# A graph network on one core: the table copy on SP from the first phase, weights prepared early, and Pool's row gathers with a lead of eleven sets

## The chip, the core and the metric

The kernel runs on one core of a Trainium2 chip as one program. Its metric is device time in microseconds. Five engines run their own instruction streams and meet through semaphores: TensorE (PE), VectorE (DVE), ScalarE (ACT), GpSimd (POOL) and SyncE (SP). Transfers are issued by an engine's sequencer (in rows `SPq`, `ACTq`) and carried out by 16 DMA engines.

## The reference

The graph has N = 50000 nodes with D = 256 features, and E = 50000 edges `src -> dst`, sorted by `dst`.

```python
h = relu(layernorm(x))                       # rows of 256
x = x + segment_sum(edge_weight[:, None] * h[src], dst)
h = relu(layernorm(x))
h = relu(gatv2(h, W1l, W1r, a1, b1, heads=4, ch=128, concat=True))
x = x + gatv2(h, W2l, W2r, a2, b2, heads=1, ch=256, concat=False)

def gatv2(x, Wl, Wr, att, bias, ...):        # self loops are added: N + E edges
    xl, xr = x @ Wl, x @ Wr
    e = att . leaky_relu(xl[src] + xr[dst], 0.2)       # per head
    alpha = softmax of e over the edges with the same dst
    return segment_sum(alpha * xl[src], dst) + bias
```

## The kernel before

The program is a row of phases, each a function with its own block and buffers; a barrier of all engines ends each. In the profiled execution they lie, in us from the span's start: `constants` and small loads 0 to 15, `order_edges` (L226) 15 to 39, `edge_columns` (L462) 39 to 91, `weighted_scatter` (L623, buffers `l_...`) 91 to 1520, `node_projections` (L1022, `np_...`) 1520 to 2745, `edge_softmax` (L1247, `ed_...`) 2751 to 3752, `join_tiles` (L1534) 3761 to 3798, `node_hidden` (L1766, `np_...` again) 3799 to 5221, `edge_softmax` for the second layer 5225 to 5895, `join_tiles`, and `node_output` 5960 to 6517.

**The order in a loop** is made by `pipeline` (L38). Each engine gets a list of (lag, step). In beat `b` it does each step for tile `b − lag`. The first `longest lag + unroll` beats and the last ones are written out; between them stands a hardware loop whose body holds `unroll` beats. `wait_count` (L68) waits for a semaphore; `settle` (L75) adds one to a semaphore of its own between a wait and what follows it. `unroll` is U = 4 in the scatter phase and GROUP_UNROLL = 48 in the edge phases.

**The copy.** `x1` begins as a copy of `x` (in rows both carry the name `x`; a copy is `x<-in_x_dram` at L223). `copy_chunks` (L217) issues some of its 126 chunks of 400 KB, and chunk `i` waits for chunk `i − 3`. ACT issues 8 of them in `order_edges` and 14 + 4 in `edge_columns`; SP issues the last 100 at the start of `weighted_scatter`, ahead of its loads of first and last destinations.

**The scatter.** 392 tiles of 128 edges go in 98 sets of M = 4 tiles. For a set DVE copies the source indices (`stage`, L812) and the columns, Pool gathers 4 × 128 rows of `x` by indirect DMA (`gather`, L929), DVE takes row statistics, ACT normalises, PE adds up edges with an equal destination inside the set, ACT drains the sums (`drain`, L730), DVE computes the destination indices (`index`, L851), and Pool adds the sums into `x1` by an indirect DMA that accumulates (`scatter`, L938). The first scatter waits for the whole copy, scatter `n` for the landing of scatter `n − 1`. Pool's list is `[(6, scatter), (1, gather)]`: five sets, 20 gathers, are issued ahead of the first scatter. `index` of set `n` waits for the landing of scatter `n − 4`, as buffers go round in fours.

**The weights.** `node_projections` loads W1l and W1r (four loads of 256 KB on SP, L1072) ahead of its first rows (`np_x`, L1079); DVE folds the attention vector into further columns and splits the weights into a rounded part and a rest (`split_weights`, L961), and PE waits for that. `node_hidden` does the same for W2l and W2r with eight loads of 128 KB (L1805), ahead of its rows (`np_l`, L1812).

**The edge phases.** 49 groups of G = 8 tiles. SP's list for a tile is `[(0, load_rows), (0, load), (21, store)]`, the last two once a group. `load` brings the rank rows of the group (`ed_rows`, 8 × 128 ranks for every partition, L1305) and flags; DVE compares them with a lane number (`ed_pick`, L1406) for PE's selection matrix. `load_rows` brings for each tile the 128 rows of `xr` that begin at the rank of its first edge (`ed_xe`, L1330); that start is read into a register of SP:

```python
for j in range(4):
    first = sp.value_load(k["begin"][0:1, bass.ds(t.n + j, 1)], min_val=0, max_val=k["n"])
    sp.dma_start(xe_rows[c % 3][:, j].rearrange("p b w -> p (b w)"),
                 xe[bass.ds(first, P), :]).then_inc(xe_in[c % 3], 16)
```

In the trace the loaded value is a TENSOR_LOAD and its bounds a FUSED_REGOPS and a SEQ_ASSERT, all at L1329. Pool gathers the rows of `xl` by source (L1351), one indirect DMA a tile.

Of the kernel before, what the change touches and what calls it, by code (L numbers as in the profile page):

```python
# [176 lines left out]
def constants(nc, k):  # L177

    with ExitStack() as ctx:
# [4 lines left out]

        @block.gpsimd
# [40 lines left out]
def order_edges(nc, k, lists, ordered):  # L226
# [13 lines left out]
    with ExitStack() as ctx:  # L240
# [9 lines left out]
        with nc.Block() as block:  # L250
            @block.sync
            def _(sp):
                for to, a in zip(ordered, lists):
# [12 lines left out]
            @block.scalar  # L266
            def _(act):
                copy_chunks(k, act, 0, 8)
# [193 lines left out]
def edge_columns(nc, k, src, dst, weight, tables, x, x1):  # L462
# [9 lines left out]
    with ExitStack() as ctx:  # L472
# [47 lines left out]
        @block.sync  # L520
        def _(sp):
            sp.wait_ge(padded, 4 * NC + 1)
            for to, frm in loads:
                sp.dma_start(to, frm, allow_slow_non_contiguous=True).then_inc(loaded, 16)

        @block.scalar
        def _(act):
            copy_chunks(k, act, 8, 14)
# [9 lines left out]
            copy_chunks(k, act, 22, 4)  # L538
# [84 lines left out]
def weighted_scatter(nc, k, x, x1, firsts_d, lasts_d, lastv, rowv, pads):  # L623
# [6 lines left out]
    T, U = k["t"], 4  # L630
    assert T % M == 0
    SETS = T // M
    at_block = [P * i * (i + 1) // 2 for i in range(M + 1)]
# [5 lines left out]
    with ExitStack() as ctx:  # L639
        ph = Phase(nc, ctx, "l0")  # L640
        cols = [ph.sb(f"cols{q}", [P, M, 4]) for q in range(U)]
        gidx = [ph.sb(f"gidx{q}", [P, M], I32) for q in range(U)]
        xd = [ph.sb(f"xd{q}", [P, M, D]) for q in range(U)]
# [17 lines left out]
        counts, some, ones = ph.sb("counts", [P, NH]), ph.sb("some", [P, NH]), ph.sb("ones", [P, P])  # L661
        totals = [ph.sb(f"totals{q}", [P, NC, P]) for q in range(2)]
        last, empty, gap = ph.sb("last", [P, NH]), ph.sb("empty", [P, NH]), ph.sb("gap", [P, NH])
        placed = [ph.sb(f"placed{q}", [P, NH]) for q in range(2)]
# [3 lines left out]
        differ = ph.sb("differ", [k["h1"], 2, 512])  # L668
# [5 lines left out]
        gathered, added = ph.sems("gathered", U), ph.sem("added")  # L674
# [9 lines left out]
        def _(sp):  # L684
            copy_chunks(k, sp, 26, k["x1_copies"])
# [26 lines left out]
        def _(act):  # L712
            def deviation(t):
                act.wait_ge(s["moments"], t.n + 1)
                wait_count(act, s["inverse"], t.n - U + 1)
                nc.scalar.activation(sd[t.slot][:], mv[t.slot][:, :, 1], ACT.Sqrt,  # L716
                                     bias=k["eps"][:, 0:1]).then_inc(s["root"], 1)

            def normalise(t):
                act.wait_ge(s["shift"], t.n + 1)  # L720
                wait_count(act, s["acc_ready"], t.n - 1)
                for i in range(M):
                    ins = nc.scalar.activation(hd[t.slot % 2][:, i, :], xd[t.slot][:, i, :], ACT.Relu,  # L723
                                               bias=nm[t.slot][:, i:i + 1], scale=rs[t.slot][:, i:i + 1])
                ins.then_inc(s["normed"], 1)

            def drain(t):
                act.wait_ge(s["acc_ready"], t.n + 1)
                wait_count(act, added, 16 * M * (t.n - U + 1))
                nc.scalar.copy(sums[t.slot][:], acc[t.slot % 2][:].rearrange("p (i d) -> p i d", i=M)  # L730
                               ).then_inc(s["sums_ready"], 1)

            pipeline(act, SETS, U, [(5, drain), (4, normalise), (3, deviation)])

        @block.tensor
        def _(pe):
            def row_of(t):
# [3 lines left out]
                for i in range(M):  # L741
                    ins = nc.tensor.transpose(row[t.slot % 2][:, i * P:(i + 1) * P],
                                              cols[t.slot][:, i, 0:1].to_broadcast([P, P]), k["ident"][:])
                ins.then_inc(s["row_ready"], 1)

            def total(t):

                c, a, h = t.slot, acc[t.slot % 2], hd[t.slot % 2]
# [19 lines left out]
            pipeline(pe, SETS, U, [(1, row_of), (5, total), (3, histogram)])  # L768
# [21 lines left out]
        def _(dve):  # L790
# [6 lines left out]
            nc.vector.memset(k["lastidx"][:], SKIP).then_inc(s["padded"], 1)  # L797

            def hot(t):
# [3 lines left out]
                for i in range(M):  # L803
                    nc.vector.tensor_scalar(at_lo[c][:, i, :], k["steps"][:, 0:P], cols[t.slot][:, i, 2:3], None,
                                            ALU.is_equal)
                    ins = nc.vector.tensor_scalar(at_hi[c][:, i, :], k["steps"][:, 0:NH], cols[t.slot][:, i, 3:4],
# [3 lines left out]
            def stage(t):  # L810
                wait_count(dve, gathered[t.slot], 16 * M * t.u)
                nc.vector.tensor_copy(gidx[t.slot][:], k["ci"][:, bass.ds(M * t.n, M), 1]).then_inc(s["gidx_ready"], 1)  # L812
                wait_count(dve, s["sidx_ready"], t.n - U + 1)
                wait_count(dve, s["row_ready"], t.n - U + 1)
                nc.vector.tensor_copy(cols[t.slot][:], k["li"][:, bass.ds(M * t.n, M), :]
# [1347 lines left out]
```

## Time and profile before

| what | value |
|---|---|
| three timed runs | 6524.10, 6513.02, 6526.28 us; median 6524.1 |
| profiled execution | 6519.34 us; span 6517.6 us |
| mean granted clock of TensorE | 0.874 |
| busy share PE / PEld / DVE / ACT / POOL | 71 / 60 / 77 / 59 / 59% |
| DMA | 1365.57 MB, mean 210 GB/s |

The share of an engine is a mean over phases with different limits, so the page's forty slices come first:

```profile
PE   2256565666999999888888869999999967772000
DVE  4266666665888888799989868999899887885666
POOL 1388888883333333344444358888888776665776
DMA  6644444455666666599999855555555488887998
```

Each digit is the busy share of 163 us in tenths. The scatter phase is slices 1 to 9 (Pool at 8), the projections 10 to 16 (PE at 9), the first edge phase 18 to 23 (DMA and DVE), the hidden layer 24 to 31 (PE), the second edge phase 33 to 36, the output 37 to 40 (DMA).

### The profile page before, as it was taken

The page shows a single profiled execution, that of the slowest core. Times are in us where ns is not written, and L with a number is a line of the kernel's source. Part 1 is how long each engine was busy: PE and PEld are TensorE (multiplying, and loading weights), DVE is VectorE, ACT ScalarE, POOL GpSimd, SP SyncE. Part 2 cuts the span into 40 slices and gives each one's busy share as a digit, 9 for nine tenths or more (in the row PEclk, how much of TensorE's full clock was granted, in tenths as well). Part 3 has the DMA queues.
Part 4 walks back from the last instruction along what each step waited for, and adds up shares of the span by engine and source line. Part 5 has one row for each costly group of instructions (what it writes and reads, how often), then busy time and mean ns, then how long its engine had stood idle before and what let it go on. Part 6 is the DMA issues. An engine that isn't in the chain of part 4 may idle for free. (4 is left out here: it accounts for less than half of the span.)

```text
span 6517.6 us, 128522 instructions
## 1 busy us (share of the span) xinstructions
PE 4656.5 (71%) x25998; PEld 3897.6 (60%) x25998; DVE 5022.4 (77%) x20950; ACT 3850.8 (59%) x10322; POOL 3872.8 (59%) x3946
## 2 busy tenths in 40 slices
PE   2256565666999999888888869999999967772000
PEld 1144444446999999844444459999999944441000
DVE  4266666665888888799989868999899887885666
ACT  0022222224777777688989958888888834442333
POOL 1388888883333333344444358888888776665776
PEclk9577777778999999999999979999999988996555
DMA  6644444455666666599999855555555488887998
GB/s 210 184 81 81 80 82 80 81 81 139 213 215 216 218 217 217 208 330 332 332 323 342 305 176 200 199 192 180 187 182 175 149 251 249 250 261 242 327 316 277
DMA packets 689264, 1365.57 MB, mean 210 GB/s; under 512 B 104740, under 2 KB 315133, under 8 KB 688872
## 3 DMA queue, kind: packets, MB, share of 16 engines
q1 hardware_dynamic: 448536, 799.43, 37.4%
q0 software_dynamic: 226656, 500.50, 27.7%
q10 hardware_dynamic: 13744, 62.56, 2.6%
q14 instruction: 280, 2.29, 0.1%
q8 instruction: 48, 0.79, 0.1%
HBM read 862.14 MB, written 623.75 MB: 228 GB/s over the span
## 5 line engine op out<-in xcount | busy, mean ns | idle before, releaser
L1351 POOL DMA_INDIRECT ed_gl<-xl,ed_idx x784 | 824.8, 1052 | 756.0 <-ACT ed_v L1378 459.8
L1957 PE MATMUL np_op<-np_w_part,np_hTa 128*128 128x258 f32 x6256 | 1042.8, 289 | 49.9 <-DVE np_lr L1861 49.5
L1527 PE MATMUL ed_spread<-ed_xe,ed_pick 128*128 128x258 f32 x2352 | 752.2, 431 | 365.5 <-DVE ed_pick L1406 325.9
L1957 PEld LDWEIGHTS np_op<-np_w_part,np_hTa 128*128 128x128 f32 x6256 | 858.9, 190 | 76.4 <-issue 75.9
L1527 PEld LDWEIGHTS ed_spread<-ed_xe,ed_pick 128*128 128x128 f32 x2352 | 412.6, 200 | 770.9 <-DVE ed_pick L1406 559.4
L1010 POOL DMA_INDIRECT xr<-np_lr,np_at x391 | 383.6, 981 | 819.5 <-ACT np_lr L1199 788.5
L1238 PE MATMUL np_lp<-np_w_part,np_hTa 128*128 128x344 f32 x3128 | 777.9, 332 | 0.0
L947 POOL DMA_INDIRECT x<-l_sums,l_sidx x392 | 618.0, 1577 | 259.9 <-issue 229.1
L1362 ACT ACTIVATE ed_ab<-ed_g 128x512 f32<-128x512 f32 (+1 forms) x784 | 410.3, 523 | 492.6 <-DVE ed_g L1414 478.2
L716 ACT ACTIVATE l_sd<-l_mv,kept_eps 128x4 f32<-128x4 f32 x98 | 29.1, 297 | 1037.6 <-DVE l_mv L866 1037.6
L1424 DVE CUSTOM_DVE_ANT_0 ed_ab<-ed_ab,kept_a,ed_g 128x128 f32<-128x128 f32 (+1 forms) x1960 | 635.5, 363 | 0.0
L1957 PE MATMUL np_op<-np_w_part,np_hTb 128*128 128x258 f32 x3128 | 627.6, 282 | 0.0
L754 PE MATMUL l_acc<-l_hd,l_same 128*128 128x256 f32 x1960 | 606.0, 481 | 18.8 <-ACT l_hd L723 18.8
L754 PEld LDWEIGHTS l_acc<-l_hd,l_same 128*128 128x128 f32 x1960 | 491.8, 257 | 115.1 <-ACT l_hd L723 21.1
L1238 PEld LDWEIGHTS np_lp<-np_w_part,np_hTa 128*128 128x128 f32 x3128 | 524.9, 189 | 0.0
L934 POOL DMA_INDIRECT l_xd<-in_x_dram,l_gidx x392 | 414.3, 1057 | 172.7 <-issue 118.9
L1901 ACT ACTIVATE np_hT<-np_hp,kept_b 128x128 f32<-128x128 f32 x1564 | 431.6, 336 | 140.2 <-DVE np_hTb L1851 137.5
L1238 PE MATMUL np_lp<-np_w_part,np_hTb 128*128 128x344 f32 x1564 | 501.4, 321 | 0.0
L1378 ACT ACTIVATE ed_v<-ed_gl,ed_p 128x128 f32<-128x128 f32 x1568 | 495.4, 387 | 0.9 <-PE ed_acc L1516 0.6
L1737 POOL DMA_INDIRECT np_agg<-oute,np_at x391 | 422.9, 1082 | 120.2 <-POOL np_at L1727 60.3
L1737 POOL DMA_INDIRECT out_agg<-oute,out_at x391 | 392.1, 1003 | 164.3 <-issue 106.6
L1892 ACT ACTIVATE np_scaled<-np_agg,np_fac 128x128 f32<-128x128 f32 x1564 | 487.1, 364 | 3.6 <-DVE np_mix L1842 2.4
(282 smaller groups left out, 12730.8 us busy)
## 6 DMA issues: line engine op xcount, KB each, us to landing
oute<-ed_out SPq DMA_DIRECT2D x49, 2080.0 KB
ed_xe<-xr SPq DMA_DIRECT2D x392, 258.0 KB
xl<-np_lr SPq DMA_DIRECT2D x65, 1548.0 KB
np_l<-xl SPq DMA_DIRECT2D x65, 1536.0 KB
ed_xe<-xr SPq DMA_DIRECT2D x392, 129.0 KB
oute<-ed_out SPq DMA_DIRECT2D x49, 1032.0 KB
xl<-np_lr SPq DMA_DIRECT2D x65, 774.0 KB
np_x<-x SPq DMA_DIRECT2D x65, 768.0 KB
```

The source lines that it names most:

```text
L754: ins = nc.tensor.matmul(a[:, j * D:(j + 1) * D], same[c][:, at_block[i] + j * P:at_block[i] + (j + 1) * P], h[:, i, :], start=(i == j), s ...
L934: pool.indirect_dma_start(xd[t.slot][:, i, :], None, x, bass.IndirectOffsetOnAxis(gidx[t.slot][:, i:i + 1], 0), bounds_check=k["n"] - 1).t ...
L947: pool.indirect_dma_start(x1, bass.IndirectOffsetOnAxis(sidx[t.slot][:, i:i + 1], 0), sums[t.slot][:, i, :], None, bounds_check=k["n"] + M ...
L1238: ins = nc.tensor.matmul(out, h[:, c * P:(c + 1) * P], w_parts[part][:, c].rearrange("p i f -> p (i f)")[:, i * B:(i + 1) * B], start=(n = ...
L1351: pool.indirect_dma_start(gl[t.slot % U][:].rearrange("p b w -> p (b w)"), None, xl, bass.IndirectOffsetOnAxis(idx[S.q][:, S.j:S.j + 1], 0 ...
L1378: ins = nc.scalar.activation(v[t.slot % 2][:, h * C:(h + 1) * C], flat(gl[t.slot % U])[:, h * C:(h + 1) * C], ACT.Copy, scale=p[S.q][:, h ...
L1424: ins = nc.vector.tensor_tensor_reduce(a[:, h * C:(h + 1) * C], a[:, h * C:(h + 1) * C], att[:, h * C:(h + 1) * C], 1.0, b[:, F + h:F + h ...
L1527: ins = nc.tensor.matmul(spread[t.slot % 2][:, b, 0:WB], pick[t.slot % 3][:], xe_rows[c % 3][:, t.slot % 4, b, :], start=True, stop=True)
L1737: pool.indirect_dma_start(b["agg"][S.q][0:p, j, :], None, oute, bass.IndirectOffsetOnAxis(b["at"][S.q][0:p, j:j + 1], 0), bounds_check=k[" ...
L1892: ins = nc.scalar.activation(scaled[:, h * C:(h + 1) * C], b["agg"][S.q][:, j, h * C:(h + 1) * C], ACT.Copy, scale=b["fac"][S.q][:, 0, j, ...
L1901: ins = nc.scalar.activation(hT[:, q * P:(q + 1) * P], hp[c][:, q * P:(q + 1) * P], ACT.Relu, bias=k["b1"][:, q:q + 1])
L1957: ins = nc.tensor.matmul(op[q][:, i, 0:G + 2], h[:, c * P:(c + 1) * P], w_parts[part][:, c, i, :], start=(n == 0), stop=(n == 3 * KC - 1))
```

## The change

1. **Copy.** SP issues all 126 chunks: 6 in `constants`, 3 in the block of small loads, 11 behind the loads of `order_edges`, 26 behind those of `edge_columns`, and the last 80 in `weighted_scatter`. ACT's copies go.
2. **Scatter phase.** Pool's program is written out for all 98 sets, with no loop and no `settle`. Before scatter `n` stand all gathers up to tile `4 × (n + lead)`, where the lead falls evenly from 11 sets to 5 over 93 sets. There are 12 buffers for gathered rows and indices instead of 4. The other engines' loops get 12 beats a body, and their lags grow by 8, except for the index copy. Several small buffers of the end share memory with the row buffers.
3. **Weights.** A class `Weights` loads and splits. W1 is loaded by ACT at the start of `weighted_scatter` and split by DVE there ahead of its first index copy; W2 is loaded by SP in the first `join_tiles`, behind its loads of row ends, and split by DVE there behind `pd` (L1609). `node_projections` and `node_hidden` begin without either.
4. **Edge phases.** The rank rows are loaded a group ahead, the first ones before the loop. Four start values are read by one call without the runtime bounds check.

```diff
 # order_edges / edge_columns / weighted_scatter, SP
+                copy_chunks(k, sp, 9, 11)
...
+            copy_chunks(k, sp, 20, 26)
...
-            copy_chunks(k, sp, 26, k["x1_copies"])
+            copy_chunks(k, sp, 46, k["x1_copies"])
 # weighted_scatter, ACT and DVE
+            w.load(act)
...
-            pipeline(act, SETS, U, [(5, drain), (4, normalise), (3, deviation)])
+            pipeline(act, SETS, X, [(L + 5, drain), (L + 4, normalise), (L + 3, deviation)])
...
             nc.vector.memset(k["lastidx"][:], SKIP).then_inc(s["padded"], 1)
+            w.split(nc, dve)
...
-            pipeline(dve, SETS, U, [(4, inverse), (0, stage), (3, offset), (4, shift), (2, match), (3, index), (2, hot),
-                                    (3, statistics), (3, moments)])
+            pipeline(dve, SETS, X, [(L + 4, inverse), (0, stage), (L, stage_columns), (L + 3, offset), (L + 4, shift),
+                                    (L + 2, match), (L + 3, index), (L + 2, hot), (L + 3, statistics),
+                                    (L + 3, moments)])
 # weighted_scatter, Pool (U, X = 4, 12; L, AHEAD, KEPT = 8, 11, 5)
-            pipeline(pool, SETS, U, [(6, scatter), (1, gather)])
+            done = 0
+            for n in range(SETS):
+                ahead = AHEAD - (AHEAD - KEPT) * n / (SETS - KEPT)
+                upto = min(T, int(M * (n + ahead)))
+                while done < upto:
+                    gather(done)
+                    done += 1
+                if n == 0:
                     for i, copied in enumerate(k["x1_copied"]):
                         pool.wait_ge(copied, 16 * ((k["x1_copies"] - i + 2) // 3))
+                scatter(n)
 # edge_softmax, SP
-                wait_count(sp, s["same_ready"], S.start - 5 * G)
-                settle(sp, k["passed"]["sp"])
-                sp.dma_start(rows[r][:], ranks_d[bass.ds(S.start * P, G * P)].partition_broadcast(P)
-                             ).then_inc(rows_in[r], 16)
+                r = (t.slot // G + 1) % 6
+                if not (t.static and t.n + G >= T):
+                    wait_count(sp, s["same_ready"], S.start - 4 * G)
+                    settle(sp, k["passed"]["sp"])
+                    sp.dma_start(rows[r][:], ranks_d[bass.ds((S.start + G) * P, G * P)].partition_broadcast(P)
+                                 ).then_inc(rows_in[r], 16)
...
-                for j in range(4):
-                    first = sp.value_load(k["begin"][0:1, bass.ds(t.n + j, 1)], min_val=0, max_val=k["n"])
+                _, firsts = nc.values_load_multi_w_load_instructions(
+                    k["begin"][0:1, bass.ds(t.n, 4)], engines=[mybir.EngineType.SP], min_val=0, max_val=k["n"],
+                    skip_runtime_bounds_check_because="a rank is the number of nodes before a node, at most n")
+                for j, first in enumerate(firsts):
...
+            sp.dma_start(rows[0][:], ranks_d[0:G * P].partition_broadcast(P)).then_inc(rows_in[0], 16)
             pipeline(sp, T, UN, [(0, load_rows), (0, opening(load)), (21, closing(store))])
 # join_tiles, SP and DVE
+            if w:
+                w.load(sp)
+                sp.wait_ge(w.loaded, w.loads)
...
             nc.vector.tensor_tensor(pd[:], pj[:], ends[:, :, F:F + H], ALU.mult).then_inc(s["pd_ready"], 1)
+            if w:
+                w.split(nc, dve)
```

`Weights.load` and `Weights.split` do what `split_weights` and the loads at L1072 and L1805 did: the same loads, and on DVE the same products, casts and differences, with one wait fewer on the way.

## Rows read from the trace of the kernel before

In a timeline row the columns are: start in us, length in us, engine (SPq is SP's sequencer), line, operation, out<-in, count of equal instructions taken together, and in brackets the idle time before it and what ended it.

**Rows 1.** table of stretches: start:end and length, engines, PEclk, DMA share, GB/s

```profile
652.00:815.00 163.00, 94.77 (x350) 74.98 (x349) 107.13 (x443) 42.33 (x78) 132.51 (x101) 0.77 0.49 80
...
3423.00:3586.00 163.00, 137.94 (x435) 74.67 (x436) 153.60 (x792) 150.29 (x409) 71.48 (x76) 0.98 0.96 343
...
5280.00:5400.00 120.00, 91.64 (x339) 60.68 (x338) 104.65 (x443) 54.23 (x160) 80.32 (x85) 0.94 0.94 275
...
5400.00:5520.00 120.00, 88.05 (x305) 60.67 (x305) 94.52 (x397) 48.82 (x143) 74.41 (x80) 0.87 0.84 244
```

**Rows 2.** timeline of SP in order: start us, length us, queue, line, issue, count

```profile
51.51 0.26 SPq L524 DMA_DIRECT2D cols_raw_prv<-ordered_dst  x1
...
91.11 152.83 SPq L223 DMA_DIRECT2D x<-in_x_dram  x100
...
95.47 26.52 SPq L223 DMA_DIRECT2D x<-in_x_dram  x15
...
160.93 39.04 SPq L223 DMA_DIRECT2D x<-in_x_dram  x27
```

**Rows 3.** the page's costliest groups, then the timeline of Pool

```profile
L947 POOL DMA_INDIRECT x<-l_sums,l_sidx x392 | 618.0, 1577 | 259.9 <-issue 229.1
...
120.38 1.02 POOL L934 DMA_INDIRECT l_xd<-in_x_dram,l_gidx  x1 [0.30 <-issue]
...
250.18 1.64 POOL L947 DMA_INDIRECT x<-l_sums,l_sidx  x1 [128.77 <-issue]
```

**Rows 4.** timelines of Pool, DVE and ACT, two sets of the scatter's steady part

```profile
710.09 1.55 POOL L947 DMA_INDIRECT x<-l_sums,l_sidx  x1 [0.30 <-issue]
...
713.89 0.17 DVE L851 TENSOR_TENSOR l_sidx<-l_off,l_cols 128x4 int32<-128x4 f32 x1 [3.81 <-DMA x<-l_sums,l_sidx]
...
717.39 1.62 POOL L947 DMA_INDIRECT x<-l_sums,l_sidx  x1 [0.30 <-issue]
...
730.33 1.63 POOL L947 DMA_INDIRECT x<-l_sums,l_sidx  x1 [0.30 <-issue]
...
731.02 0.99 ACT L730 COPY l_sums<-l_acc 128x1024 f32<-128x1024 f32 x1
```

**Rows 5.** timelines of SP and DVE, start of the node projections

```profile
1522.44 1.31 SPq L1079 DMA_DIRECT2D np_x<-x  x3
...
1526.58 0.29 DVE L975 CUSTOM_DVE_ANT_0 np_junk<-np_w,kept_a 128x128 f32<-128x128 f32 x1 [27.48 <-DMA np_w<-in_L_gnn_W1r_dram]
...
1533.99 0.42 DVE L1106 BATCH_NORM_STATS2 np_st<-np_x 128x6 f32<-128x256 f32 x1
```

**Rows 6.** timeline of DVE, first join and start of the hidden layer

```profile
3787.43 0.17 DVE L1612 TENSOR_TENSOR join_denp<-join_den,join_fac 128x16 f32<-128x16 f32 x1 [15.67 <-PE join_carried L1667]
...
3822.51 0.18 DVE L1682 TENSOR_TENSOR np_met<-np_agg,kept_neg 128x24 f32<-128x24 f32 x1 [5.95 <-DMA np_agg<-oute,np_at]
```

**Rows 7.** waits (total us, times, longest), edge softmax 1 (two), then 2

```profile
DVE ed_pick L1406 <- DMA ed_rows<-ranks: 34.4, 29, 3.8
...
DVE ed_p L1464 <- issue: 20.0, 5, 4.1
...
DVE ed_pick L1406 <- DMA ed_rows<-ranks: 75.4, 39, 4.6
...
SPq L77 <- ACT ed_out L1387: 23.8, 12, 10.1
```

**Rows 8.** timeline of SP, one group of edge softmax 2

```profile
5541.69 0.33 SPq L1305 DMA_DIRECT2D ed_rows<-ranks  x1
...
5554.89 0.43 SPq L1305 DMA_DIRECT2D ed_rows<-ranks  x1
```

**Rows 9.** one line's instructions on SP: ns min/median/max, first and last start

```profile
L1329 SPq FUSED_REGOPS  x1360: 42/152/183, 2751.4 to 5870.6; - x195
...
L1329 SPq TENSOR_LOAD <-kept_begin x784: 262/275/1676, 2750.9 to 5870.3; - x196
```

**Rows 10.** timeline of DVE, start of edge softmax 1

```profile
2762.38 0.48 DVE L1406 TENSOR_SCALAR ed_pick<-ed_rows,kept_place 128x128 f32<-128x128 bf16 x2 [9.79 <-DMA ed_rows<-ranks]
```

More of the change, by code:

```diff
@@ L641, in weighted_scatter @@
         cols = [ph.sb(f"cols{q}", [P, M, 4]) for q in range(U)]
-        gidx = [ph.sb(f"gidx{q}", [P, M], I32) for q in range(U)]
-        xd = [ph.sb(f"xd{q}", [P, M, D]) for q in range(U)]
+        gidx = [ph.sb(f"gidx{q}", [P, M], I32) for q in range(X)]
+        rows_in = ph.sb("xd", [P, X, M * D])
+        xd = [rows_in[:, q, :].rearrange("p (m d) -> p m d", m=M) for q in range(X)]
+        late = [rows_in[:, 3 + q // 2, q % 2 * 512:q % 2 * 512 + 512] for q in range(10)]
         hd = [ph.sb(f"hd{q}", [P, M, D]) for q in range(2)]
@@ L660, in weighted_scatter @@
         at_hi = [ph.sb(f"at_hi{q}", [P, M, NH], BF16) for q in range(2)]
[L661 to L664, printed above, removed]
+        ones = ph.sb("ones", [P, P])
+        counts, some, last, empty, gap = [a[:, 0:NH] for a in late[0:5]]
+        placed = [a[:, 0:NH] for a in late[5:7]]
+        totals = [a.rearrange("p (c l) -> p c l", c=NC) for a in late[7:9]]
         place_t = [ph.sb(f"place_t{q}", [P, NC, P], I32) for q in range(2)]
@@ L729, in drain @@
                 wait_count(act, added, 16 * M * (t.n - U + 1))
-                nc.scalar.copy(sums[t.slot][:], acc[t.slot % 2][:].rearrange("p (i d) -> p i d", i=M)
+                nc.scalar.copy(sums[t.slot % U][:], acc[t.slot % 2][:].rearrange("p (i d) -> p i d", i=M)
                                ).then_inc(s["sums_ready"], 1)
-            pipeline(act, SETS, U, [(5, drain), (4, normalise), (3, deviation)])
+            pipeline(act, SETS, X, [(L + 5, drain), (L + 4, normalise), (L + 3, deviation)])
+            act.wait_ge(w.loaded, w.loads)
         @block.tensor
@@ L938, in scatter, with gather @@
-            def scatter(t):
-                if t.static and t.n == 0:
+            def gather(tile):
+                n, i = divmod(tile, M)
+                c = n % X
+                if i == 0:
+                    pool.wait_ge(s["gidx_ready"], n + 1)
+                    wait_count(pool, s["normed"], n - X + 1)
+                pool.indirect_dma_start(xd[c][:, i, :], None, x, bass.IndirectOffsetOnAxis(gidx[c][:, i:i + 1], 0),
+                                        bounds_check=k["n"] - 1).then_inc(gathered[c], 16)
@@ L1035, in node_projections @@
         ph = Phase(nc, ctx, "np1")
-        w_sb = ph.sb("w", [P, KC, 2 * F])
-        w_parts = [ph.sb(f"w_part{i}", [P, KC, 2, F + H], F32R) for i in range(2)]
         B = 2 * (F + H) // 3
@@ L1069, in _ @@
         def _(sp):
-            for i, w in enumerate((wl, wr)):
-                for c in range(KC):
-                    sp.dma_start(w_sb[:, c, i * F:(i + 1) * F], w[c * P:(c + 1) * P, :]).then_inc(s["weights"], 16)
             def load(t):
@@ L1094, in _ @@
         def _(dve):
-            dve.wait_ge(s["weights"], 16 * 2 * KC)
-            n = split_weights(nc, dve, w_sb, [a[:, :, :, 0:F] for a in w_parts],
-                              [fold] + [a[:, :, :, F:F + H] for a in w_parts], k["a1"], H, junk, s["order"])
-            dve.wait_ge(s["order"], n)
-            nc.vector.memset(junk[:, 0:1], 0.0).then_inc(s["split"], 1)
             def statistics(t):
@@ L1563, in join_tiles @@
         s = {n: ph.sem(n) for n in names}
+        w = Weights(ph, *weights) if weights else None
         block = ctx.enter_context(nc.Block())
@@ L1802, in _ @@
         def _(sp):
-            for i, w in enumerate((w2l, w2r)):
-                for c in range(KC):
-                    sp.dma_start(w_sb[:, c, i * G:(i + 1) * G], w[c * P:(c + 1) * P, :]).then_inc(s["weights"], 16)
             def load(t):
@@ L2102, in gnn @@
         k["x1_chunks"].append((x1[N:N + M * P, :], x[0:M * P, :]))
-        with ExitStack() as early:
+        halves = lambda st, name, K, W: [st.enter_context(nc.sbuf_tensor(f"{name}{i}", [P, K // P, 2, W], F32R))
+                                         for i in range(2)]
+        with ExitStack() as first, ExitStack() as early:
+            w1 = halves(first, "w1_part", D, F1 + H)
             sb = lambda name, shape, dt=F32: early.enter_context(nc.sbuf_tensor(f"early_{name}", shape, dt))
```

185 lines of the change are left out of this document (91 added, 94 removed).

## Prediction

> **What bounds the kernel now.** I read the table of stretches first, because the share of busy time hides that each phase has its own limit. In the weighted scatter the only engine near full is Pool: 132.51 us busy of 163, in 101 instructions, with DMA at 0.49 [rows 1]. There the reader is to see that nearly every Pool instruction is an indirect DMA and that the idle part is a fixed 0.30 us between them [rows 4]. In the first edge softmax DMA stands at 0.96 with DVE and ACT at 150 and more of 163; in the second one DMA is at 0.94 in one stretch and 0.84 in the next, and no engine is above 105 of 120 [rows 1], so something that these columns don't count sets its pace. I then read the waits of both edge stretches [rows 7], and the issue list of SP for one group of the second [rows 8]. The two projection phases and the output phase are not touched in their steady part; only their starts are.
>
> All terms below are against the profiled execution, 6519.3 us with a span of 6517.6. The median of the three timed runs is 6524.1, which is 4.8 above; I carry the difference over to that.
>
> **1. The copy.** Alone, 27 chunks are issued in a stretch of 40 us, 1.48 each; with 20 row gathers of Pool beside them 15 chunks take 26.52 us [rows 2]. So a gather costs the copy (26.52 − 15 × 1.48) / 20 = 0.22 us. Check: 100 × 1.48 + 20 × 0.24 = 152.8, the length of SP's run of 100 from 91.11 [rows 2]. After the change SP has 46 chunks behind it when the scatter phase starts, in place of 26. Its 26 chunks of the edge-column phase begin after its last column load at 51.51 and need 26 × 1.48 = 38.5 us, to 90.3, just short of the 91.11 at which the scatter phase's copy starts today [rows 2]. I take 94 as the start, as flag stores share the DMA (91 to 96). Then 80 × 1.48 = 118.4, 44 gathers × 0.22 = 9.7, and 1 MB of weights, 2.5 chunks or 3.8: SP's run ends at 226 instead of 91.11 + 152.83 = 243.9, and the first scatter, 6.2 us behind that end now [rows 2, 3], comes at 232 instead of 250.2: **−18** (−5 if the small loads are held up by the copy, −30 if the 46 are all done and the phase starts at 91 with gathers free). The 44 gathers are 44 × (1.02 + 0.30) = 58 us of Pool [rows 3]. They begin behind DVE's weight split, which I put some 17 us into the phase (weights landing beside the copy, then part 3's 7.4), so they end near 170 and the copy hides both; 60 us of cover are left.
>
> **2. Pool's lead.** Before, 20 of 392 gathers are issued ahead of the first scatter: Pool waits 128.77 us behind the twentieth at 120.38 [rows 3]. Now 44 are. The distance between two sets is 12.94 us (717.39 to 730.33, [rows 4]), in it four scatters of 1.577 + 0.30 [rows 3, 4], so a gather occupies (12.94 − 7.51) / 4 = 1.36. Pool is full, so each gather moved under the copy goes out of the path: 24 × 1.36 = **−32.7** (0 if something else holds the set at 12.9). Is anything late next? Scatter n waits for the landing of n−1; DVE sees a scatter of 710.09 landed at 713.89, 2.2 us behind its end [rows 4], and with three gathers (4 us) between two sets that stays hidden. The chain behind it ends with the sums at 731.02 + 0.99 [rows 4], and the set that needs them is due two periods after 730.33, near 756: 24 us of slack. At the end nothing is left to gather and each set waits for the landing of the one before; that is so today and stays. Writing Pool out removes only loop branches, whose cost in the rows is nil (0.30 everywhere): 0.
>
> Here the Trainium skill speaks against the change. DVE's loop body in this phase grows from 4 beats to 12, and in the edge phases, whose body is 48 tiles, DVE waits for "issue" about once a pass, 4.0 us each (20.0 us in 5, [rows 7]). "Runtime: NRT & Kernel Launch", section Instruction fetch mechanics, says that a taken branch whose target has left the fetched pages stalls the engine; by it DVE would stall some 4 us at each of 6 passes here. By the slack above that is 0; by the rule with the slack gone it would be +24.
>
> **3. First weights.** Their load and split leave the start of the node projections. There DVE first waits 27.48 us for them, to 1526.58, and the first row statistics stand at 1533.99; the rows are requested at 1522.44 behind four weight loads [rows 5]. Without those the rows are requested 1.9 us earlier, near 1520.5; the last weight load, issued just ahead of 1522.44, was seen landed at 1526.58, so a load takes some 4 to 5 us, and statistics begin at 1525.5: **−8.5** (0 to −13, the whole way from 1520.5). PE, which sets this phase's pace, starts behind them.
>
> **4. Second weights.** Eight loads (1 MB) now stand beside the head gathers of the join: **+1.5** (0 to +3; 1 MB is 3.8 us by the copy's pitch). DVE's split, of the same size as the first one's 1533.99 − 1526.58 = 7.4 us [rows 5], fits into its idle 15.67 us before 3787.43 [rows 6], if the weights are in by then. In the hidden-layer phase DVE's first wait that counts is for gathered heads, until 3822.51 [rows 6], and these share DMA with the same 1 MB, 3.8 us, which now goes out of their way: **−3.5** (0 to −6).
>
> **5. Rank rows a group ahead.** DVE stands 29 times, 34.4 us in all, for rank rows in the first edge phase and 39 times, 75.4 us, in the second [rows 7]. The load is now issued with its own group; a group earlier it has 13 us more in the second phase [rows 8] and as much at least in the first. In the first phase DMA is at 0.96 [rows 1], so the work behind it may not come faster; I take a third, **−12** (0 to −34). The first load also moves ahead of the loop: at the first phase's start DVE waits 9.79 us for it [rows 10], most of it queue and landing, and the second's start is built alike: **−5** for both (0 to −18).
>
> **6. Four values at once.** In the second edge phase SP is the pace: from one rank load to the next 13.2 us (5541.69 to 5554.89, [rows 8]), with eight row loads in it, and next to no waits of its own (23.8 us in 12 of the phase's 49 groups, [rows 7]). Each row load carries a TENSOR_LOAD of 275 ns and a check, for the most part of 152 ns and a gap as long behind it [rows 9]. Four values loaded together need the loads, not the checks: 0.28 off each, 8 × 0.28 = 2.2 us, leaving SP at 11.0. What is late next is DMA. A group has nine Pool instructions (eight gathers and an index copy), so the stretch with 85 of them in 120 us runs at 12.7 us a group and the one with 80 at 13.5 [rows 1], 13.1 in the mean. At the 0.96 of the first phase the one could go to 12.7 × 0.94 / 0.96 = 12.4, the other to 13.5 × 0.84 / 0.96 = 11.8: 12.1 in the mean, above SP's 11.0 and above DVE's 104.65 × 12.7 / 120 = 11.1. That is 1.0 a group, for 45 groups (four I leave out for running in and out): **−45**, with the second phase's share of part 5 in it (−20 if only the slow stretches gain, −75 if DMA lets it go to 11.5). In the first phase SP's issue is not on the path, as it waits for ACT there, and this is worth nothing.
>
> This floor takes DMA's busy share as the measure, and the 0.94 stretch moved 275 GB/s where the 0.96 of the first phase moved 343 [rows 1]. The Trainium skill, "Perfetto Trace Analysis", section Identifying the Most-Contended Engine, warns of that measure: with 16 engines their occupancy misleads, and HBM utilization should be taken. By bytes a group could go to 12.7 × 275 / 343 = 10.2, and then DVE's 11.1 would be next: 45 × (13.1 − 11.1) = −90. That is a rival below; I hold with the share, as the first phase's stalls at 0.96 show that it limits there.
>
> **Sum:** −18 − 32.7 − 8.5 + 1.5 − 3.5 − 12 − 5 − 45 = −123. The execution goes from 6519 to about 6396, and on the basis of the median to **6400**.
>
> **Rivals.** *Forecast* (0.60), 6360 to 6440. *The edge phases are held by DMA* (0.18): neither the waits nor SP's issue time come back, as a load that is issued earlier only takes its bandwidth from another. For it: 0.96 in the first phase; against it: 0.84 in a stretch of the second. Parts 1 to 4 and the starts stay, −18 − 32.7 − 10.5 − 5 = −66: 6458. *Everything comes back* (0.10): DMA doesn't hold, DVE does. Then all 34 us of rank waits go in the first phase, 13 at the starts, and 75 to 90 in the second, −183 to −198 with parts 1 to 4: 6326 to 6341. For it: the rank waits are waits of DVE, the fullest engine, and the bytes above; against it, the share would have to go above the 0.96 seen, or each byte to take less of it. *Stalls of the longer loop bodies come through* (0.06): six passes of 4.0 us, on one engine or on two in turn, +24 to +48: 6424 to 6448; for it the "issue" rows [rows 7], against it the slack of 24 us. *The other side: Pool's written-out program stalls on its own instruction supply* (0.06). 784 indirect DMAs with their register set-up stand in a row, never repeated. At 4 us a set, the size of the other "issue" waits, it is 98 × 4 = +392, 6790; it eats the whole gain from 123 / 98 = 1.25 us a set, a gap of 0.46 instead of 0.30. Against it: the beats ahead of the loop are also written out, and at 120.38 they show the same 0.30 [rows 3].
>
> **How the numbers follow.** The likeliest case gives 6400. Its own range with the two DMA-bound and stall cases is 6335 to 6470, which leaves out the Pool case, half of the case where everything comes back and some tails, under 2 in 10. About 0.2%, 13 us, is what can be told from no change. All cases but the last are faster: 0.94; of the last, 0.02 lies around its point of break-even and 0.04 above.
>
> **What will show it.** Copy: SP's last chunk near 226, first scatter near 232. Lead: 44 gathers before it, and in the steady part three to four gathers between scatter sets, 12.6 us apart, with gaps still 0.30; the scatter phase ends near 1470. Weights: no DVE wait of 27 us at the projections' start, statistics 5 us after its begin. Edge phases: no pick waiting for rank rows; SP's group of the second phase at 11 us with waits, and the second phase under 600 us against 640. I am wrong if the set distance stays at 12.9 with DVE or DMA as releaser, if the copy ends no earlier than 240, or if the second edge phase keeps its 13 us a group at a DMA share of 0.9 or more.

## The result, and the profile after

The kernel after takes 6481.16 us in the median (6478.37 to 6483.34, 4 runs) against 6522.73 (6513.02 to 6526.28, 4 runs): a ratio of 0.9938, with a 95% interval of 0.9921 to 0.9956. It is faster by 42 us, 0.6%, where 124 us were forecast; 6481 lies above the range of 6335 to 6470. The profiled execution has a span of 6476.7 us, 40.9 under the one before.

The page's slices after, to be laid beside those of before:

```profile
PE   1366656667889898978888859999999988882000
DVE  4366666656777777779999958989999989995666
POOL 2588888873222232344444427888888877775776
DMA  7644444455555555569999966555555559997998
```

The eye should stop at slices 10 to 17. Before, PE stood at 9 there (the first node projections); now it is at 8 and 9 in turn, DVE fell from 8 to 7, and the block is one slice longer. That phase had lost only its start to the change.

So I cut both traces at the same instructions: the first row statistics, the first clearing of `ed_e` of each edge phase, the clearing of `join_ends` of each join, and the hidden layer's first `np_met`. The distances, in us:

| stretch | before | after | difference | forecast |
|---|---|---|---|---|
| to the first row statistics | 1534.0 | 1490.6 | −43.4 | −59.2 |
| node projections | 1217.0 | 1348.9 | **+131.9** | 0 |
| edge softmax 1 | 1010.1 | 977.9 | −32.2 | −12 and its part of −5 |
| join and start of the hidden layer | 61.4 | 56.1 | −5.3 | −2 |
| hidden layer | 1402.1 | 1396.1 | −6.0 | 0 |
| edge softmax 2 | 674.5 | 590.2 | −84.3 | −45 and its part of −5 |
| rest | 618.5 | 616.9 | −1.6 | 0 |

Six of the seven rows went the way that was forecast, or stayed, and together make −173. One that was not in the sum, the node projections, took 132 of it back.

That row is seen in the line of the statistics: one instruction for each of 391 tiles, with the first and last start at the end (ns min/median/max, then us). First the kernel before:

```profile
L1106 DVE BATCH_NORM_STATS2 np_st<-np_x x391: 393/420/426, 1534.0 to 2701.9; 128x6 f32<-128x256 f32 x196
```

and the same line after:

```profile
L1122 DVE BATCH_NORM_STATS2 np_st<-np_x x391: 394/421/430, 1490.6 to 2790.3; 128x6 f32<-128x256 f32 x196
```

The instruction is as long as it was, but the 391 take 1299.7 us instead of 1167.9. What lies between shows in the waits of the kernel after, from 1650 to 2600 (total us, times, longest):

```profile
DVE np_g L1155 <- issue: 97.7, 15, 6.9
PEld np_lp L1253 <- issue: 85.3, 15, 6.1
PE np_lp L1253 <- DVE np_g L1156: 82.2, 15, 5.9
```

None of the three rows exists for the kernel before; there the longest wait of `np_g` in this stretch is this one:

```profile
DVE np_g L1139 <- ACT np_lr L1199: 104.6, 225, 0.6
```

After the change DVE stands 6.5 us for "issue", that is for nothing that the view of waits shows, 15 times in 950 us, and PE waits behind it. 950 / 15 is 63 us: one pass of the loop, whose body is 18 tiles. In the timeline of DVE after, one such place:

```profile
1992.01 0.33 DVE L1155 TENSOR_TENSOR np_g<-np_lr,np_lp 128x172 f32<-128x172 f32 x1 [0.59 <-ACT np_lr L1215]
...
2000.93 0.33 DVE L1155 TENSOR_TENSOR np_g<-np_lr,np_lp 128x172 f32<-128x172 f32 x1 [6.33 <-issue]
```

The trace's full list of instructions, with the register and branch instructions that the views leave out, has between these two the COMPARE_BRANCH that ends the loop's body, at 1993.04, and the first sequencer instruction of the next pass at 1998.57. From the branch's end that is 5.5 us; in the kernel before the same place takes 0.23. I call it the jump back's wait below. Both bodies are 351 instructions.

PE pays twice: it runs dry near 1996.5, stands until 2001.8, and starts again at a lower granted clock. From the table of stretches of the kernel after, 2 us each, first while DVE waits and PE still has work, then just behind the wait, then a little later:

```profile
1994.00:1996.00 2.00, 2.00 (x15) 2.00 (x14) 0.60 (x4) 1.97 (x4) 0.18 (x1) 1.00 1.05 378
...
2002.00:2004.00 2.00, 2.00 (x8) 2.00 (x9) 2.00 (x12) 0.00 (x0) 0.00 (x0) 0.50 0.00 0
...
2006.00:2008.00 2.00, 2.00 (x15) 1.98 (x14) 0.53 (x7) 1.47 (x4) 0.00 (x0) 1.00 0.00 0
```

0.50 is the lower of the clock's two levels (1.2 GHz against 2.4); there PE does 8 matmuls in 2 us instead of 15.

The rest of the profile after. The copy on SP and the first scatter, then sets with three and with four gathers between them (timelines of SP and Pool):

```profile
54.66 182.17 SPq L227 DMA_DIRECT2D x<-in_x_dram  x106
...
243.11 1.64 POOL L955 DMA_INDIRECT x<-l_sums,l_sidx  x1 [59.86 <-issue]
...
254.85 1.63 POOL L955 DMA_INDIRECT x<-l_sums,l_sidx  x1 [0.30 <-issue]
...
798.82 1.62 POOL L955 DMA_INDIRECT x<-l_sums,l_sidx  x1 [0.30 <-issue]
...
811.77 1.63 POOL L955 DMA_INDIRECT x<-l_sums,l_sidx  x1 [0.30 <-issue]
```

243.11 answers to 250.18 [rows 3], and 11.74 and 12.95 to the constant 12.94 [rows 4].

The starts, in DVE's timeline after, answering to [rows 5, 6]:

```profile
1490.58 2.06 DVE L1122 BATCH_NORM_STATS2 np_st<-np_x 128x6 f32<-128x256 f32 x6 [26.76 <-DMA np_x<-x]
...
3844.12 0.17 DVE L1637 TENSOR_TENSOR join_denp<-join_den,join_fac 128x16 f32<-128x16 f32 x1 [9.14 <-PE join_carried L1692]
...
3873.49 0.18 DVE L1707 TENSOR_TENSOR np_met<-np_agg,kept_neg 128x24 f32<-128x24 f32 x1 [7.19 <-DMA np_agg<-oute,np_at]
```

The second edge phase, 5290 to 5830, in the table of stretches of the kernel before

```profile
5290.00:5830.00 540.00, 399.76 (x1438) 270.06 (x1439) 446.08 (x1877) 230.97 (x678) 341.42 (x360) 0.91 0.88 256
```

and after:

```profile
5290.00:5830.00 540.00, 438.70 (x1665) 283.52 (x1663) 510.66 (x2182) 265.25 (x785) 404.23 (x422) 0.97 0.99 295
```

The same 540 us hold 422 Pool instructions instead of 360: 11.5 us a group of nine instead of 13.5. DVE is now at 510.66 of 540, and DMA at 0.99. Most of what DVE has left is one "issue" wait a pass of its own (waits of the kernel after, same stretch):

```profile
DVE ed_p L1483 <- issue: 18.2, 5, 4.3
```

### The profile page after: what moved, and what is told of

It reads as the page before. It is cut to its first block and busy times, and to the rows that moved or that the text cites. A ratio compares the mean times of both kernels' runs of the same rounds, so it can differ in the third digit from the quotient of the medians.

```text
span 6476.7 us, 124982 instructions
## 1 busy us (share of the span) xinstructions
PE 4674.8 (72%) x25998; PEld 3902.1 (60%) x25998; DVE 4996.7 (77%) x20948; ACT 3838.9 (59%) x10322; POOL 3863.4 (60%) x3946
## 3 DMA queue, kind: packets, MB, share of 16 engines
q14 instruction: 371, 3.04, 0.1%
## 5 line engine op out<-in xcount | busy, mean ns | idle before, releaser
L1967 PE MATMUL np_op<-w_part,np_hTa 128*128 128x258 f32 x6256 | 1041.5, 288 | 42.6 <-DVE np_lr L1872 41.9
L1546 PE MATMUL ed_spread<-ed_xe,ed_pick 128*128 128x258 f32 x2352 | 738.6, 425 | 264.4 <-DVE ed_pick L1425 183.4
L1967 PEld LDWEIGHTS np_op<-w_part,np_hTa 128*128 128x128 f32 x6256 | 861.9, 190 | 68.4 <-issue 67.9
L1253 PE MATMUL np_lp<-w_part,np_hTa 128*128 128x344 f32 x3128 | 795.0, 338 | 99.0 <-DVE np_g L1156 99.0
L1967 PE MATMUL np_op<-w_part,np_hTb 128*128 128x258 f32 x3128 | 633.9, 284 | 0.0
L1253 PEld LDWEIGHTS np_lp<-w_part,np_hTa 128*128 128x128 f32 x3128 | 543.5, 196 | 102.9 <-issue 102.9
L1253 PE MATMUL np_lp<-w_part,np_hTb 128*128 128x344 f32 x1564 | 511.5, 327 | 0.0
L1967 PEld LDWEIGHTS np_op<-w_part,np_hTb 128*128 128x128 f32 x3128 | 487.1, 190 | 0.0
```

Source lines behind the costliest of these rows:

```text
L1253: ins = nc.tensor.matmul(out, h[:, c * P:(c + 1) * P], w_parts[part][:, c].rearrange("p i f -> p (i f)")[:, i * B:(i + 1) * B], start=(n = ...
L1546: ins = nc.tensor.matmul(spread[t.slot % 2][:, b, 0:WB], pick[t.slot % 3][:], xe_rows[c % 3][:, t.slot % 4, b, :], start=True, stop=True)
L1967: ins = nc.tensor.matmul(op[q][:, i, 0:G + 2], h[:, c * P:(c + 1) * P], w_parts[part][:, c, i, :], start=(n == 0), stop=(n == 3 * KC - 1))
```

## Experiments

Where a single time is given below, one execution was taken; it is read by the distances between the same marks. For the same code these agree within 2 us in the projections, 7 in the stretch to the first statistics, 20 in the first edge phase and 30 in the second. The 30 is the spread of the kernels with the change (590 to 618 us in eight executions); the kernel before, with 96 memsets or the new copy or neither, took 674.5 to 681.3.

**Is it the place of the loop in DVE's instruction stream?** Two theories. A: the loop's place; the scatter phase's DVE loop grew and the weight split left, so that all DVE code behind stands elsewhere. B: the data; the prepared weights stand elsewhere in SBUF. The edit moves the loop alone:

```diff
 # end of DVE's part of weighted_scatter
+            for i in range(128):                      # 256, 96, 32, 64, 10, 44 in the other runs
+                nc.vector.memset(spare[:, i:i + 1], 0.0)
```

> The kernel after, with 128 one-column memsets more at the end of DVE's part of the scatter phase (some 8 us, in the 26.8 us that DVE is idle there). Theory A (instruction supply): the node projections lost 132 us because DVE's loop body there, 351 instructions as before, now lies so in its instruction stream that each jump back to its start waits 5.5 us instead of 0.23; 128 places further on it lies well again, a pass of 18 tiles takes 54.9 us instead of 62.5, and the time is 6481 - 130 = 6350. Theory B (data): the prepared weights lie elsewhere in SBUF, or are used from another buffer, and this slows PE and DVE; then nothing changes but some microseconds: 6475 to 6490.

Measured: 6485.66 us (6482.74 to 6490.18), ratio 0.9945 (0.9928 to 0.9962) to the kernel before. Against the kernel after next to nothing has changed: the jump back still waits 5.5 us and the projections take 1349.5. Theory A missed its number here.

> The same with 256 memsets. Theory A, if places repeat every 256 instructions: the jump back waits 5.5 us again, the pass takes 62.5 us and the time is about 6481 (a few us more, for 15 us of memsets in 26.8 us of idle time). If what counts is only that something stands ahead of the loop: 6350. Theory B: 6481.

Measured: 6490.52 us, jump back 5.5 us, projections 1348.7.

> The kernel before, with 96 such memsets in the same place; nothing else of the change. By the count of instructions in the two traces this loop body starts 96 places further on (modulo 256) in the kernel after than in the one before. Theory A: the jump back now waits 5.5 us here too, a pass goes from 54.9 to 62.5, and the time from 6524 to about 6655. Theory B: 6524 to 6530.

Measured: 6672.59 us; jump back 5.4 us, projections 1355.4 instead of 1217.0. In a kernel with none of the change, 96 memsets of 0.06 us bring the loss. B falls: the weights are loaded and split here as they always were. (The runs below settle it once more: all runs with memsets have the same buffers, and differ in the number of memsets alone.) But 128 and 256 more didn't cure it, so the period that I had in mind (256) was wrong. The queue of instruction transfers gave the other one. In the page's part on queues, after:

```profile
q14 instruction: 371, 3.04, 0.1%
```

3.04 MB in 371 packets are 8.2 KB each. I took such a packet for 128 instructions, which the runs below test. The kernel before has 280 packets. In the stretch from 1650 to 2600 alone the kernel after has

```profile
q14 instruction: 75, 0.61, 0.2%
```

which is five a pass, and the kernel before has 1. The trace's list of packets ties them to the stall: in each of the 18 waits of the kernel after a packet of 8192 bytes on this queue ends 1.60 to 1.66 us before the sequencer goes on. DVE's jump back is the only one that waits in this stretch (SP's takes 0.12 us, ACT's 0.19), so what it waits for is its own instructions. With a period of 128 the first two runs put the loop back where it was, and 96 + 32 should restore the place of before.

> The kernel after, with 32 memsets more ahead of the node projections' loop on DVE. 128 and 256 more left the stall, 96 more gave it to the kernel before; the instruction queue of the trace moves some 8.2 KB a packet (3.04 MB in 371), which is 128 instructions if one takes 64 bytes. Theory A with a period of 128: 96 + 32 = 128 puts the loop back where it lay in the kernel before, the jump back waits 0.23 us, a pass takes 54.9 us, some 90 instruction packets go, and the time is 6481 - 130 = 6350. Theory C (the place is only in part what counts, something else in the change keeps the loop slow): about 6483 again.

Measured: **6346.48 us** (6343.10 to 6350.05, 5 runs) against 6528.55 (6519.51 to 6537.86), ratio 0.9721 (0.9707 to 0.9734). The jump back waits 0.24 us, the projections take 1210.4. The table of stretches of this run, 1650 to 2600:

```profile
1650.00:2600.00 950.00, 950.00 (x6252) 944.82 (x6251) 824.28 (x4221) 751.32 (x1615) 319.69 (x365) 1.00 0.64 217
```

and of the kernel after without the 32 memsets:

```profile
1650.00:2600.00 950.00, 867.77 (x5497) 859.90 (x5496) 724.73 (x3710) 659.64 (x1420) 278.39 (x320) 0.96 0.57 191
```

PE is full again (950.00 of 950), at a granted clock of 1.00 instead of 0.96, and the instruction packets are back at 276:

```profile
q14 instruction: 276, 2.26, 0.1%
```

> The same with 64 memsets. Theory A with a period of 128: a body of 351 lies in three blocks of 128 only if it starts in the first 34 places of one; 64 more puts it, as 0 and 128 more do, into four blocks: the stall stays, about 6483. If any other place but that of the kernel after would do: 6350.

Measured: 6500.43 us, jump back 6.2 us, projections 1331.0. And one thing more: here the hidden layer's DVE loop (285 instructions), which never waited before, waits 3.9 us at each jump back, and that layer takes 1420.9 instead of 1396.1; 457 packets. So the place that is good for one loop can be bad for the next.

> The kernel after with 10 memsets ahead of the projections' loop on DVE. Starts of that loop modulo 128, counted from the traces: 73 does not stall (kernel before, 32 more), 41 and 105 do; the hidden layer's loop of 285 does not stall at 119, 118, 87 and 86, and does at 23. If a loop stays without stall where it touches no more than three blocks of 128 (a body of 351 starting in the first 34 places of a block, one of 285 in the first 100), the block begins between relative 42 and 51, and 10 more (relative 51) is just inside: no stall, 6350. If the good places are only a few around 73: stall, 6485.

Measured: 6348.66 us, jump back 0.23 us, projections 1209.2. Ten instructions more, issued within 0.2 us, are worth 132 us.

> The same with 44 memsets (relative 85). By the three blocks the good places end between 75 and 84, so this stalls again: 6485. If all that counts is to be near the place of the kernel before, 12 further on should do as 32 did: 6350.

Measured: 6456.43 us, jump back 6.3 us, projections 1331.4. All places together, counted in the trace's instruction list, modulo 128 from an arbitrary zero (the count is good to two or so, as some records are missing):

| body on DVE | place, no wait (0.2 us) | place, wait of 3 to 6 us |
|---|---|---|
| 351 (projections) | 73 (before, 32 more), 51 (10 more) | 41 (after; 128, 256 more; before with 96), 105 (64 more), 87 (44 more) |
| 285 (hidden layer) | 119, 118, 96, 87, 86, 2 | 23 (64 more) |
| 511, 587, 803 | none | every place seen |

This fits a loop being kept where it touches at most three blocks of 128: a body of 351 has then 34 good starts of 128, one of 285 has 100, one above 384 none. One block boundary, at about 42 to 51 of this count, satisfies every row, and the last two runs were forecast from it.

**The copy.**

```diff
-            copy_chunks(k, act, 8, 14)       # and 0, 8 and 22, 4 on ACT
+            copy_chunks(k, sp, 20, 26)       # and 0, 6 and 6, 3 and 9, 11 on SP
-            copy_chunks(k, sp, 26, k["x1_copies"])
+            copy_chunks(k, sp, 46, k["x1_copies"])
```

> The kernel before with the copy part of the change alone: all chunks on SP from the first phase on. The prediction had the first scatter at 232 instead of 250.2 (with 44 gathers and the weights in the way, so some 223 here). Theory now: the edge-column phase's small stores of flags hold the copy back to a third of its rate for some 12 us, and SP's 26 chunks keep the phase open until 106 instead of 91; then the first scatter comes at about 235 here, and the whole is 10 to 15 us faster. Rival: it was the weights and the gathers that held the copy, then it comes at 223 to 226.

Measured: first scatter at 237.86, first statistics at 1524.0 instead of 1534.0 (6513.76 us in all). That is 12.3 us for the copy alone; the 24 further gathers and the weights then cost 243.11 − 237.86 = 5.3. Both are differences of single executions: with the same code ahead of it the first scatter came between 246.0 and 253.9 in the kernel before and its variants, and between 243.0 and 246.9 with the change. What slows it is seen in the queues of the kernel after from 67 to 88 (packets, MB, share of 16 engines):

```profile
q1 hardware_dynamic: 568, 2.42, 63.4%
q10 hardware_dynamic: 1788, 0.71, 31.4%
```

The flag and rank stores (q10, on ACT) take a third of the DMA engines' time for 0.71 MB in 1788 packets of 0.4 KB, and the copy gets 6 chunks in 21 us, where 14 would fit.

> The kernel after with 32 memsets as before, and only 10 instead of 26 chunks of the copy behind the column loads, so that none runs beside the stores of flags and ranks and the scatter phase opens near 91 instead of 106. Theory: the copy is limited by what DMA carries, and the small stores took a part of that time; leaving the time unused costs more than sharing it: first scatter at 250 to 254, and the time near 6355. Rival: the late opening of the phase (gathers and weights behind it) is what made the first scatter late: then it comes at 230 to 236 and the time is 6335 to 6340.

The edit, on the kernel with 32 memsets: `copy_chunks(k, sp, 20, 10)` and `copy_chunks(k, sp, 30, ...)`. Measured: first scatter at 242.85, first statistics at 1490.6; 6329.55 us in one execution, of which 9.6 of the 17 under the 32-memset run stand in the second edge phase, whose code is the same. Both forecasts missed. No chunk was issued from 66.4 to 82.6, and the copy ended where it ended with chunks in that time: the stores, left alone, are done sooner, and the scatter phase opens at 82.5. That fits a copy whose end is the sum of all that DMA has to carry, in whatever order; neither the phase's late opening nor the sharing sets it. Whether 10 is better than 26 in the total is not settled by one run.

**The edge phases**, each half alone in the kernel before.

```diff
-                r = t.slot // G                              # e7: rank rows a group ahead
-                sp.dma_start(rows[r][:], ranks_d[bass.ds(S.start * P, G * P)]...
+                r = (t.slot // G + 1) % 6
+                    sp.dma_start(rows[r][:], ranks_d[bass.ds((S.start + G) * P, G * P)]...
-                    first = sp.value_load(k["begin"][0:1, bass.ds(t.n + j, 1)], ...   # e8: four at once
+                _, firsts = nc.values_load_multi_w_load_instructions(k["begin"][0:1, bass.ds(t.n, 4)], ...
```

> The kernel before with the rank rows loaded a group ahead, alone. The prediction gave -12 in the first edge phase, -5 at the two starts and held SP's issue for the pace of the second: so about 6507 in all. Theory now: DVE's 129 us of waits for rank rows go to 5, but in the second phase SP's issue of row loads still sets the pace (13.2 us a group) and other waits take their place: first phase -20, second -10. Rival: the rank rows were the pace; then the second phase falls by the whole 84 us, to about 590 us.

Measured: 6486.34 us; first edge phase 969.5 (−40.6), second 675.0 (+0.5). The whole gain of the first phase, and nothing in the second, though DVE waited 75 us for rank rows there [rows 7]. In its waits (5290 to 5830) no row of DVE on rank rows is left, and these stand in its place:

```profile
PE ed_spread L1529 <- DMA ed_xe<-xr: 36.9, 15, 4.4
PEld ed_spread L1529 <- DMA ed_xe<-xr: 28.8, 12, 4.1
SPq L77 <- ACT ed_out L1389: 0.5, 1, 0.5
```

SP has next to no wait for others (0.5 us): its issue, with a jump back of 4.3 us in each pass, is the pace, and what is issued late is now `ed_xe` instead of `ed_rows`.

> The kernel before with the four start values loaded at once, alone. The prediction had 0 in the first edge phase and -45 in the second. Theory now: SP's loop body falls from 485 and 449 instructions to some 314 and 278, so its jump back no longer waits 4 to 5 us, and its issue is 3 us a group shorter: the second phase falls by 60 to 84 us and the first by 0 to 10; in all about 6445. Rival (rank rows were the pace): the second phase falls by under 30.

Measured: 6489.86 us; first phase 1001.2 (−8.9), second 647.2 (−27.3). In its waits (same stretch)

```profile
DVE ed_pick L1408 <- DMA ed_rows<-ranks: 43.7, 27, 4.1
SPq L77 <- ACT ed_out L1389: 141.5, 39, 6.9
```

SP has time again, and the rank rows are what is late. Its loop in this phase is down from 449 instructions to 281, but its jump back still waited 4.2 us.

> The kernel before with the four start values at once, and 24 increments of a semaphore that nobody waits for ahead of SP's loop in the second edge phase. With the four values alone that loop (281 instructions) waited 4.2 us at each of its five jumps back, which 24 places more should end by the same count. If these waits lie on the path: the second phase goes from 647 to 626 us. If what holds it then is the rank rows (43.7 us of DVE waits in 540): 640 to 647.

```diff
+            for _ in range(24 if name == "ed2" else 0):
+                settle(sp, k["passed"]["sp"])
             pipeline(sp, T, UN, [(0, load_rows), (0, opening(load)), (21, closing(store))])
```

Measured: 6453.58 us; SP's jump back 0.2 us, second phase 623.1. So with the five waits of 4.2 us went 24 us, and four values at once are worth 51 where the loop lies well (one execution each). In the kernel after it does (0.2 us); there both halves together give 84. The page's instruction packets fall along with SP's waits: 280 in the kernel before, 242 with the four values, 218 with the loop moved as well.

## Why the prediction was wrong

**The step that failed** stands in its first part: "The two projection phases and the output phase are not touched in their steady part; only their starts are." In the code that is so. In DVE's instruction stream it isn't: everything behind the scatter phase moved, by 96 places modulo 128, and the first projections' loop fell from a good place to a bad one: +131.9 us where the sum had 0, 18 jumps at 7.3 each. PE, which sets this phase's pace, stands idle for 5.48 of them (82.2 us in 15 passes). The other 1.85 are slower matmuls, which fits the lower clock behind each wait: from 1650 to 2600 a matmul takes 157.9 ns of PE in the mean (867.77 us for 5497), and 152.8 in the kernel before (950.00 for 6217). With the loop moved back the same change takes 6346.48, 182 us under the kernel before, so the sum of 124 was off there too: too small, by the edge phases above all.

**The rule was at hand, and was put to the wrong loop.** The prediction weighed what the Trainium skill says in "Runtime: NRT & Kernel Launch", section Instruction fetch mechanics (a taken branch whose target has left the fetched pages stalls) against the scatter phase's grown DVE body, and had the stalls hidden there. They are: the body is 587 instructions, each jump back waits 3 us, and the sets follow each other at Pool's pace. What wasn't asked is which other loops stand behind it. The same section of the Trainium skill gives blocks of 256 instructions and room for two. By that a body of 351 touches a third block from 94 of 256 starts, so of two starts that lie 128 apart one at least would have no wait (an estimate from that page's figures). Here 128 more changed nothing, and neither did 256; 10, 32, 44 and 64 follow a period of 128 with three blocks. The measurement decides.

**Copy, −18.** It was −7.1. The term that was mis-sized is the start of the scatter phase's 80 chunks: 94 in the sum, 106 in the trace (12 us, the share of the small stores). Whether the gathers and the weights were over-priced, 5.3 us against 24 × 0.22 + 3.8 = 9.1, can't be told from executions that differ by more than this.

**Pool's lead, −32.7.** From first to last scatter start it was 1254.5 us (250.18 to 1504.63) and is 1225.1 (243.11 to 1468.17): −29.4. Gaps stayed at 0.30, and the written-out program didn't stall. 24 gathers less show as sets of 11.7 among sets of 13.0. This step held, in mechanism and size.

**First weights, −8.5.** From the last scatter's start to the first statistics 29.4 us became 22.4: −7.0. **Second weights, −2** in sum: −5.3; the split fits into DVE's idle time, which fell from 15.67 to 9.14, and of the +1.5 for the loads nothing shows.

**Rank rows, −12 and −5.** In the first phase the two came to −32 (−40.6 alone; −29 to −48 over the runs with the whole change): a third of the waits was taken, where nearly all came back, and no row of DVE on rank rows is left. The argument was that DMA at 0.96 would hold the work behind; it didn't.

**Four values, −45 with the rank rows.** It was −84, and −57 to −84 over the eight runs with the whole change. Three sizes failed. The floor of 12.1 us a group, from a DMA share of at most 0.96: the share went to 0.99 and the group to 11.5. SP's own jump back, some 4.2 us in each pass of six groups, which the 13.2 us of one group don't show and which went with the shorter loop. And the loads themselves: the sum took off the checks alone, but four loads of 275 ns became one of 466 ns as well. The page of the Trainium skill that the prediction quoted ("Perfetto Trace Analysis", section Identifying the Most-Contended Engine: take HBM utilization, not occupancy) was the better guide: DMA moves 295 GB/s here against the 343 of the first phase [rows 1], and DVE, 510.66 of 540 busy and 18.2 in its own jump back, is what holds now. In the edge phases the rival "Everything comes back" came nearest, −116.5 where it had −122 to −137; SP's jump back was in neither.

## What to carry to other kernels

A change that adds instructions to an engine or takes some away moves every loop behind it on that engine; before costing anything at zero, list the loops that follow, with the length of their bodies, and in the result look at "issue" waits that come once a pass. Here bodies of 281 to 351 instructions were kept or lost by their place alone, those of 432 and more on DVE, ACT and SP waited at every place seen, and ten idle instructions decided over 132 us. So try two or three shifts of the loop before judging the change itself. Two halves of a change can each look worthless or small alone (0 and −27, or −51 with the loop well placed) and give −57 to −84 together, where each removes the wait that the other uncovers.

## What the runs showed of the hardware

- A jump back on DVE costs 0.23 us or 3 to 6 us (medians of a loop), by the loop's place modulo 128 instructions and its length; SP likewise 0.2 or 4 to 5 (446 and more always, 281 by its place), and ACT 2.5 us with a body of 432, its longest, and 0.2 with 268 and less. PE's bodies of up to 561 didn't wait in any run (0.06).
- In a wait of the projections' loop an instruction packet of 8192 bytes ends 1.6 us before the engine goes on, in all 18 of them; while it waits this loop draws five packets a pass, in the kernel before one in 950 us.
- Instruction packets (q14 in the page's queue rows) count it: 276 to 281 in these two kernels without the projections' stall, 366 to 376 with it, 457 with the hidden layer's too.
- Four values read at once are one TENSOR_LOAD in the trace (196 of them, 466 ns in the median), where one value alone took 275 ns [rows 9].
